# First-layer calls in pairs on TensorE, a third activation half-buffer, and two transposes per tile instead of four

**Profile.** One profiled execution on the slowest core, in us unless ns is written; L12 is line 12 of the kernel. 1 busy time (PEld: TensorE's weight loads), 2 busy tenths in 40 slices (PEclk: granted clock), 3 DMA queues, 4 the chain that ended last, 5 costly groups with the idle time before them and its releaser, 6 DMA issues.

```text
span 917.4 us, 55564 instructions
## 1 busy us (share of the span) xinstructions
PE 847.1 (92%) x25216; PEld 542.6 (59%) x25216; DVE 763.8 (83%) x1143; ACT 456.9 (50%) x1281; POOL 656.3 (72%) x401
## 2 busy tenths in 40 slices
PE   1889999989999999999999999999999999999995
PEld 0546666655666666566666666655666566566664
DVE  4899888988889888788898888888888889888860
ACT  0355555545555555445555554555555455555551
POOL 2677877757877776877777777767787777787851
PEclk9799999999999999999999999999999999999999
DMA  8866788877788887778888876878888678888810
GB/s 240 327 236 204 254 256 267 268 238 241 230 257 261 263 269 251 229 223 257 259 265 269 255 250 213 276 246 264 256 265 276 214 245 261 259 264 271 256 53 12
DMA packets 85451, 222.47 MB, mean 243 GB/s; under 512 B 27360, under 2 KB 35552, under 8 KB 85216
## 3 DMA queue, kind: packets, MB, share of 16 engines
q1 hardware_dynamic: 85216, 218.93, 74.2%
HBM read 214.57 MB, written 4.33 MB: 239 GB/s over the span
## 4 chain that ended last, share of the span: by engine, by line
PE 86%; DVE 5%; issue 5%; ACT 1%; POOL 1%; DMA 1%; SPq 1%; POOLq 0%; ACTq 0%
PE hP L174 48%; PE poolP L174 26%; PE scoreP L174 12%; DVE keysT L529 3%; DVE act L537 2%; ACT act L471 1%; DMA keys<-in_r_q 1%; POOL weff L418 1%; POOL weff L414 0%; DVE keysT L583 0%; SPq L320 0%; SPq L317 0%; SPq L318 0%; POOL pool_w L453 0%; DVE biast L586 0%
## 5 line engine op out<-in xcount | busy, mean ns | idle before, releaser
L471 ACT ACTIVATE act<-hP,biast 128x200 f32<-128x200 f32 x1024 | 382.1, 424 | 377.9 <-PE hP L174 377.8
L174 PE MATMUL hP<-keysT,weff 32*64 32x200 f32 x16384 | 496.0, 343 | 31.5 <-issue 14.7
L529 DVE STREAM_TRANSPOSE keysT<-keys 128x768 f32<-128x768 f32 (+1 forms) x512 | 509.1, 995 | 0.0
L174 PEld LDWEIGHTS hP<-keysT,weff 32*64 32x64 f32 x16384 | 302.1, 132 | 181.9 <-issue 135.8
L537 DVE TENSOR_TENSOR act<-hP,act 128x400 f32<-128x400 f32 x512 | 283.1, 553 | 120.3 <-ACT act L471 117.7
L414 POOL TENSOR_TENSOR weff<-qX,wp 128x1024 f32<-128x1024 f32 x128 | 243.7, 1904 | 129.0 <-PE hP L174 113.1
L418 POOL TENSOR_TENSOR weff<-weff,wk 128x1024 f32<-128x1024 f32 x128 | 303.5, 2371 | 10.0
L174 PE MATMUL poolP<-keys,pool_w 128*16 128x128 f32 x6400 | 239.1, 275 | 11.3 <-issue 9.8
L174 PEld LDWEIGHTS poolP<-keys,pool_w 128*16 128x16 f32 x6400 | 172.5, 96 | 78.3 <-issue 74.9
L453 POOL TENSOR_TENSOR pool_w<-probs_k,own_b 128x400 f32<-128x400 f32 x128 | 111.1, 869 | 111.3 <-DMA probs_k<-probs_scratch 97.4
L174 PE MATMUL scoreP<-act,w2win 128*16 128x200 f32 x2048 | 138.1, 339 | 2.3 <-issue 1.8
(11 more groups left out here) (35 smaller groups left out, 29.5 us busy)
## 6 DMA issues: line engine op xcount, KB each, us to landing
keys<-in_r_k SPq DMA_DIRECT2D x256, 576.0 KB, 5.2
keys<-in_r_k SPq DMA_DIRECT2D x128, 448.0 KB, 5.1
probs_scratch<-expd SPq DMA_DIRECT2D x32, 100.0 KB, 4.2
masks<-in_r_mask SPq DMA_DIRECT2D x128, 12.5 KB
probs_k<-probs_scratch SPq DMA_DIRECT2D x128, 12.5 KB
out_rows<-pooled SPq DMA_DIRECT2D x128, 8.0 KB
keys<-in_r_q SPq DMA_DIRECT2D x4, 256.0 KB, 5.0
act<-in_L_rec_W SPq DMA_DIRECT2D x4, 128.0 KB, 6.3
```

Of the source, the lines that this page charges most:

```text
L174: return t_.matmul(*args, **flags)
L471: a_.activation(act[:, k, a, :], hP[:, 2 * (p % HSETS) + a % 2, 0:L], ACT.Identity, bias=biast[:, n, k, a:a + 1], scale=slope).then_inc(t_ ...
L529: v_.transpose(keysT[:, n % TBUF, j0 * D:j1 * D], keys[:, n % SLOTS, j0 * D:j1 * D]).then_inc(keysT_done, 1)
```

**Timings so far.**

| | before |
|---|---|
| median of 3 runs (lowest to highest) | 927.32 us (919.16 to 929.93) |
| profiled execution, its time / its span | 919.26 us / 917.4 us |
| TensorE matmul busy | 847.1 us (92%) |
| VectorE busy | 763.8 us (83%) |
| GpSimd busy | 656.3 us (72%) |
| ScalarE busy | 456.9 us (50%) |
| HBM traffic over the span | 239 GB/s |
| chain that ended last, by engine | PE 86%, DVE 5%, issue 5% |

**Task.**

```python
B, L, D, H = (2048, 200, 128, 64)
qe = jnp.broadcast_to(q[:, None, :], k.shape)
feat = jnp.concatenate([qe, k, qe - k, qe * k], axis=-1)
h = feat @ W1 + b1
h = jnp.where(h >= 0, h, alpha[0] * h)
a = (h @ W2 + b2)[..., 0]
a = jnp.where(mask == 0, jnp.float32(NEG), a)
w = jax.nn.softmax(a, axis=-1)
return jnp.einsum('bl,bld->bd', w, k)
```

**Change tried.** In a step, TensorE now runs two first-layer calls, then the score call and the pooling call, twice. `act` has three half-tile buffers in place of two, taken in turn. A tile of 25 key rows is transposed by two instructions, of 12 and 13 rows, in place of four (6, 6, 6 and 7), and VectorE's order is adjusted to that. Room for the buffer comes from `neg`, now one column that is broadcast, and from `wq`, which now lies in `pool_w`.

```diff
-CUTS = [0, 6, 12, 18, J]
+ABUF = 3
+CUTS = [0, 12, J]
...
-        act = sb("act", [P, HALVES, QUADS, L])
+        act = sb("act", [P, ABUF, QUADS, L])
...
-        neg = sb("neg", [P, L])
+        neg = sb("neg", [P, 1])
...
-        wq = sb("wq", [P, CD, H])
...
+        wq = pool_w[:, 0, :, :].rearrange("p j b -> p (j b)")[:, 0:CD * H].rearrange("p (c h) -> p c h", c=CD)
...
-                                   act[:, k, a, :], start=(t == 0), stop=(t == HALVES * GT - 1))
+                                   act[:, (HALVES * n + k) % ABUF, a, :], start=(t == 0), stop=(t == HALVES * GT - 1))
...
                 if n <= TILES:
                     first_layer(PAIRS * n)
+                if n < TILES:
+                    first_layer(PAIRS * n + 1)
                 if 0 <= n - 1 < TILES:
                     second_layer(n - 1, 0)
-                if n < TILES:
-                    first_layer(PAIRS * n + 1)
                 if late and m <= TILES:
                     add_parts(m // GT - 1)
                 if 0 <= m < TILES and not late:
                     pool_keys(m, 0, HEAD_J)
                 if n < TILES:
                     first_layer(PAIRS * n + 2)
+                    first_layer(PAIRS * n + 3)
                 if 0 <= n - 1 < TILES:
                     second_layer(n - 1, 1)
-                if n < TILES:
-                    first_layer(PAIRS * n + 3)
                 if 0 <= m < TILES:
...
-                    free_at = m + LAG + 0.45 if early else m + LAG + 0.96
+                    free_at = m + LAG + 0.5 if early else m + LAG + 0.96
...
-                n, k, pair = p // PAIRS, p // 2 % 2, p % 2
+                n, k, pair, h = p // PAIRS, p // 2 % 2, p % 2, p // 2
                 act_e.wait_ge(main_done, p + 1)
                 if pair == 0:
-                    ge(act_e, score_done, HALVES * (n - 1) + k + 1)
+                    ge(act_e, score_done, h - ABUF + 1)
                 for a in (2 * pair, 2 * pair + 1):
-                    a_.activation(act[:, k, a, :], hP[:, 2 * (p % HSETS) + a % 2, 0:L], ACT.Identity,
+                    a_.activation(act[:, h % ABUF, a, :], hP[:, 2 * (p % HSETS) + a % 2, 0:L], ACT.Identity,
...
-            for piece in range(2):
-                transpose_piece(1, piece)
+            transpose_piece(1, 0)
 
             for n in range(STEPS):
                 g = n // GT - 1
-                transpose_piece(n + 1, 2)
                 activate(PAIRS * n - 1)
-                transpose_piece(n + 1, 3)
                 activate(PAIRS * n)
...
-                transpose_piece(n + 2, 0)
+                transpose_piece(n + 1, 1)
                 activate(PAIRS * n + 1)
                 if n % GT == 0 and 0 <= g < GROUPS:
                     mask_scores(g)
-                transpose_piece(n + 2, 1)
                 activate(PAIRS * n + 2)
+                transpose_piece(n + 2, 0)
```

More of the change, by code:

```diff
@@ L465, in scale_pair @@
                     return
-                n, k, pair = p // PAIRS, p // 2 % 2, p % 2
+                n, k, pair, h = p // PAIRS, p // 2 % 2, p % 2, p // 2
                 act_e.wait_ge(main_done, p + 1)
                 if pair == 0:
-                    ge(act_e, score_done, HALVES * (n - 1) + k + 1)
+                    ge(act_e, score_done, h - ABUF + 1)
                 for a in (2 * pair, 2 * pair + 1):
-                    a_.activation(act[:, k, a, :], hP[:, 2 * (p % HSETS) + a % 2, 0:L], ACT.Identity,
+                    a_.activation(act[:, h % ABUF, a, :], hP[:, 2 * (p % HSETS) + a % 2, 0:L], ACT.Identity,
                                   bias=biast[:, n, k, a:a + 1], scale=slope).then_inc(t_done, 1)
             def fill(g):
-                a_.activation(logits[:], neg[:], ACT.Identity, bias=nshift[:, g:g + 1]).then_inc(logits_ready, 1)
+                a_.activation(logits[:], neg[:].broadcast_to([P, L]), ACT.Identity, bias=nshift[:, g:g + 1]).then_inc(logits_ready, 1)
             act_e.wait_ge(params_in, 6 * 16)
@@ L533, in activate @@
                     return
-                k, pair = p // 2 % 2, p % 2
+                h, pair = p // 2 % ABUF, p % 2
                 dve.wait_ge(t_done, 2 * p + 2)
                 bank = 2 * (p % HSETS)
-                v_.tensor_tensor(act[:, k, 2 * pair:2 * pair + 2, :], hP[:, bank:bank + 2, 0:L],
-                                 act[:, k, 2 * pair:2 * pair + 2, :], ALU.max).then_inc(act_done, 1)
+                v_.tensor_tensor(act[:, h, 2 * pair:2 * pair + 2, :], hP[:, bank:bank + 2, 0:L],
+                                 act[:, h, 2 * pair:2 * pair + 2, :], ALU.max).then_inc(act_done, 1)
             def mask_scores(g):
@@ L577, in _ @@
             mm.then_inc(fold, 1)
-            for piece in range(2):
-                transpose_piece(0, piece)
+            transpose_piece(0, 0)
             dve.wait_ge(bias_mm, 1)
@@ L586, in _ @@
             v_.tensor_scalar(biast[:], bias[:], al1[:], None, ALU.mult).then_inc(bias_done, 1)
-            for piece in range(2, 4):
-                transpose_piece(0, piece)
+            transpose_piece(0, 1)
             dve.wait_ge(shift_mm, 1)
             v_.tensor_scalar(nshift[:], scoreP[:, 0:GROUPS], b2c[:], -1.0, ALU.add, ALU.mult).then_inc(fold, 1)
-            for piece in range(2):
-                transpose_piece(1, piece)
+            transpose_piece(1, 0)
             for n in range(STEPS):
                 g = n // GT - 1
-                transpose_piece(n + 1, 2)
                 activate(PAIRS * n - 1)
-                transpose_piece(n + 1, 3)
                 activate(PAIRS * n)
```

**Forecast.** The prediction took TensorE to bound the kernel, with VectorE nearly binding: 927 us, less 70 saved on TensorE, plus 20 given back as waits, makes 877 us, with 852 to 910 as the range.

**Effect.** Change in run time: -1.4%.

The changed kernel took 921.4 us (904.25 to 930.62, 20 runs) against 924.4 us (917.39 to 934.04) for the kernel before; the ratio of the times, changed to before, is 0.986 with an interval from 0.982 to 0.990, so about 13 us of 924. The ratio compares each kernel's runs near its fastest; over all 20 runs the medians lie only 3 us apart. The forecast was 877 us.

The account below looks back on a forecast made before the run.

Parts of the forecast that it names:

- The saving on TensorE: TensorE's chain in a quiet tile: about 0.55 us off 6.13, or 70 us over 128 tiles, if nothing else binds.
- joined first-layer calls: First-layer matmuls on TensorE: 64 in a run take about 1.57 us, not 1.72; two such runs per tile save 0.3 us.
- score calls that stand right before pooling calls of the same shape: TensorE's score calls: one placement replaces two shape changes, saving 0.11 to 0.16 us each, 0.25 us per tile.
- the stalls at instruction fetch stay: TensorE's instruction fetch: its stalls were taken to stay, with no size given.
- The 20 us that were to be given back as waits for activations and transposed keys: TensorE's waits for activations and transposed keys: about 20 us of the 70 us saved is given back.
- VectorE was to bind nearly: VectorE's transposes, maxima and masked scores: 5.7 us a tile against TensorE's new 5.6 to 5.8 us.
- The rival, that the long transposes hold up the maxima: First-layer banks freed late, TensorE waits 0.7 us or more per tile: 945 us; slower by over 1% had chance 0.07.

**Why the prediction was wrong.**

The prediction was 877 us, 852 to 910, for a kernel that took 921 us: the direction held, the size did not. The main cause is that TensorE ran out of instructions. Much of what it saved in matmuls it lost again waiting for its next block of 256 instructions, whose fetch was held up by the key loads: gaps over 0.3 us between two matmuls at such places summed to 26 us in the trace before and to 61 us in the one after. These 35 us are the largest part of the 55 us that were given back by the two traces (67 us saved in quiet tiles, a span shorter by 12), where the prediction had 20.

**The saving on TensorE was right.** The prediction took 0.55 us off a quiet tile of 6.13 us, from joined first-layer calls and from score calls that stand right before pooling calls of the same shape. The trace after shows 5.56 us, so 0.57 us less, and 1.54 us for a pair of calls where 1.57 us was forecast. Over the tiles that is 67 us.

**That "the stalls at instruction fetch stay" was the step that failed.** They were treated as a fixed sum, carried over from one kernel to the next. They are what is left when the fetch of the next block takes longer than TensorE needs for the present one. A tile is about 392 instructions, so a block of 256 lasted 6.13 x 256 / 392 = 4.0 us in a quiet tile before and 5.56 x 256 / 392 = 3.6 us after. In the trace after, the packet with the next block started a median of 1.5 us behind the start of the present one, took 1.0 us, and its first instruction ran 1.4 us later where TensorE stood waiting: 3.9 us in all, more than the 3.6 us. Before, it was 1.3 + 1.0 + 1.4 = 3.7 us, less than the 4.0 us. So what a late fetch could hide in shrank by 0.4 us, and 66 of some 180 block places stalled in place of 30. The loads themselves stood alike in both kernels: two of them were in flight at the start of 161 of 182 blocks after and of 159 of 180 before.

That these stalls hang on the loads was shown by leaving out the key loads behind the first ten tiles, with all compute kept: the kernel before then took 868 us with no such gap at all, and the changed one 832 us with 11 us of them. In that setting the change is worth 36 us, about three times the 13 us that it brings with the loads. That the moment of the loads matters beside their amount was shown by issuing the same loads 96 instructions later in each block: the gaps doubled to 122 us and the kernel took 969 us.

**The 20 us that were to be given back as waits for activations and transposed keys named the wrong engine.** VectorE was to bind nearly, and without the loads it was indeed busy for 663 of 700 us; but the longest waits that the trace puts down to its transposes end 0.10 us after GpSimd had made the first-layer weights, with the transposes done before. GpSimd is late there because it waits, for up to 6.2 us, for the softmax probabilities to come back by DMA. These waits grew from 17 to 25 us and vanished without the key loads, so they too hang on the loads.

**The rival, that the long transposes hold up the maxima, was refuted.** With four short transposes put back into the changed kernel it took 923 us, a ratio to the kernel before of 1.001 in place of 0.986, with TensorE waiting 46 us for maxima at its weight loads in place of 7 us (200 to 800 us). Two transposes without the new order on TensorE brought nothing (ratio 1.002, 0.997 to 1.007). Of these, only the two parts together made the kernel faster.

**What stays open.** Without the loads the change still falls 31 us short of the 67 us. Two thirds of the single delays found there, 23 of 36 us, lie close behind the block places, which points to the supply of instructions itself: the packet of the next block started a median of 1.1 us behind the start of the present one, where without the loads it was 0.4 us in the kernel before. No run isolated that. With the loads, 55 us went between the 67 us and the 12 us by which the span fell; some 12 us of them, beside the 35 us at the block places and the 8 us at GpSimd, are spread over shorter gaps and were not traced to one cause.

**What to carry to other kernels.**

Before a denser order on TensorE is priced, look whether the idle times marked "issue" lie 256 instructions apart: if so, time saved between two such places shortens what the next fetch can hide in, and the stalls should be forecast to grow, as here from 26 to 61 us, not to stay. A run with the large loads left out is a cheap way to see how much of an engine's idle time hangs on the memory traffic. Where a wait is put down to one engine, compare the end times of all that the instruction waits for.

**What the runs showed of the hardware.**

A stall can cost twice. In the changed kernel's timeline, 380 to 415 us, TensorE stood still for 1.66 us where its stream passes into the next block of 256 instructions, and the 55 matmuls behind it took 2.70 us (at 406.98, with the full clock, 56 took 1.61 us):

```profile
387.69 2.70 PE L175 MATMUL hP<-keysT,weff 32*64 32x200 f32 x55 [1.66 <-issue]
```

The granted clock of the stretch that follows, and of the next one (the third last column):

```profile
388.00:391.40 3.40, 3.40 (x74) 2.34 (x61) 0.77 (x2) 1.49 (x4) 0.00 (x0) 0.50 0.69 210
391.40:394.80 3.40, 3.40 (x99) 2.51 (x92) 2.84 (x4) 1.73 (x5) 1.44 (x2) 1.00 0.56 142
```

After the idle time the clock stood at 0.5, that is 1.2 of 2.4 GHz, and 74 matmuls were at work in 3.4 us where 99 were, of another mix of calls, at the full clock. In the profiled executions, from 100 us up to 60 us before the end, the kernel before had one stretch at that lower level, the changed one two, the changed one with later loads six, and the two kernels without loads none.
